# Delta rule's last level applied to the values, later key and query scaling, and two adds of a recurrence stage on swapped engines

## What was changed

In the delta rule the last level of the doubling is no longer built into the inverse. `solve` multiplies the inverse after level 4 by the values; ScalarE copies the result; `pulled` multiplies it by the last level's mask matrix; ScalarE copies; `corrected` multiplies by the inverse again; and VectorE subtracts that from the first result in `settled`, in the place of the copy that ScalarE made. Of the four tiles of keys and queries, only those of heads 0 to 2 are scaled in the short stage; the `Exp` and the scaling of the other two move into the solve stage. In the recurrence stage VectorE adds `k.h` to `k.x` after the rope, and GpSimd then adds the bias row to `k.x`.

```diff
@@ -1072,9 +1072,8 @@
         @block.gpsimd
         def _(pool):
             pool.wait_ge(w.sem, w.loaded)
-            nc.gpsimd.tensor_tensor(k.h, k.h, bc(w.bout, 1, NT), ALU.add).then_inc(s["hb"], 1)
-            pool.wait_ge(s["hb"], 1)
-            nc.gpsimd.tensor_tensor(k.x, k.x, k.h, ALU.add).then_inc(s["xh"], 1)
+            pool.wait_ge(s["xh"], 1)
+            nc.gpsimd.tensor_tensor(k.x, k.x, bc(w.bout, 1, NT), ALU.add).then_inc(s["hb"], 1)
 
         @block.vector
         def _(dve):
@@ -1093,6 +1092,7 @@
             nc.vector.tensor_tensor(w.raw, w.raw, cos, ALU.mult).then_inc(s["rope"], 1)
             dve.wait_ge(s["rope"], 3)
             nc.vector.tensor_tensor(w.raw, w.raw, tmp, ALU.add).then_inc(s["rope"], 1)
+            nc.vector.tensor_tensor(k.x, k.x, k.h, ALU.add).then_inc(s["xh"], 1)
             dve.wait_ge(s["proj"], 1)
             nc.vector.tensor_scalar(shifted, ps[64:128, 2:4, :].rearrange("p a b -> p (a b)"), w.bias[64:128, 1:2], None,
                                     ALU.add).then_inc(s["shift"], 1)
@@ -1106,7 +1106,7 @@
             for jp in range(4):
                 at = (jp % 2) * 256
                 nc.vector.tensor_copy(kkv[:, jp], ps[:, 6 + jp // 2, at:at + 256].rearrange("p (b j t) -> p b j t", b=2, j=2)).then_inc(s["kks"], 1)
-            dve.wait_ge(s["xh"], 1)
+            dve.wait_ge(s["hb"], 1)
             for i in range(NT // 2):
                 dve.wait_ge(s["out"], i + 1)
                 xv = k.x[:, 2 * i:2 * i + 2, :].rearrange("p a b -> p (a b)")
@@ -2615,8 +2615,11 @@
     qk = k.work.take(4, TOK, rows=96)
     mark = k.work.at, r.at
     vf = r.take(3, TOK)
+    root = [None] * 4
+    for n in (1, 3, 0, 2):
+        root[n] = k.work.take(TOK, rows=96)
     z, az, e, lg = [k.work.take(NT, NH0) for _ in range(4)]
-    sq, root = k.work.take(4, TOK, rows=96), k.work.take(4, TOK, rows=96)
+    sq = k.work.take(4, TOK, rows=96)
...
 
         @block.scalar
         def _(act):
-            for n in range(4):
-                act.wait_ge(s["ss"], n + 1)
-                nc.scalar.activation(root[:, n, :], ps[0:96, 2 * n:2 * n + 2, :].rearrange("p a b -> p (a b)"), ACT.Ln,
+            for i, n in enumerate((2, 0, 3, 1)):
+                act.wait_ge(s["ss"], i + 1)
+                nc.scalar.activation(root[n], ps[0:96, 2 * n:2 * n + 2, :].rearrange("p a b -> p (a b)"), ACT.Ln,
                                      bias=1e-6).then_inc(s["logs"], 1)
-            for n in range(4):
-                act.wait_ge(s["logs"], n + 1)
-                nc.scalar.activation(root[:, n, :], root[:, n, :], ACT.Exp, scale=-0.5).then_inc(s["rinv"], 1)
+            for i, n in enumerate((2, 0)):
+                act.wait_ge(s["logs"], i + 1)
+                nc.scalar.activation(root[n], root[n], ACT.Exp, scale=-0.5).then_inc(s["rinv"], 1)
 
         @block.vector
         def _(dve):
-            def unit(n):
-                dve.wait_ge(s["rinv"], n + 1)
-                if n < 2:
-                    nc.vector.scalar_tensor_tensor(qk[:, n, :], root[:, n, :], DH0 ** -0.5, qk[:, n, :], ALU.mult, ALU.mult).then_inc(s["unit"], 1)
-                else:
-                    nc.vector.tensor_tensor(qk[:, n, :], root[:, n, :], qk[:, n, :], ALU.mult).then_inc(s["unit"], 1)
-
-            def copied(j):
-                dve.wait_ge(s["vT"], j + 1)
+            def copied(i, j):
+                dve.wait_ge(s["vT"], i + 1)
                 nc.vector.tensor_copy(vt[:, j, :], ps[:, j, 0:384]).then_inc(s["vc"], 1)
 
-            for j in range(6):
-                copied(j)
-            unit(0)
-            copied(6)
-            copied(7)
-            for n in range(1, 4):
-                unit(n)
-
+            order = (4, 5, 0, 1, 6, 7, 2, 3)
+            for i in range(6):
+                copied(i, order[i])
+            dve.wait_ge(s["rinv"], 1)
+            nc.vector.tensor_tensor(qk[:, 2, :], root[2], qk[:, 2, :], ALU.mult).then_inc(s["unit"], 1)
+            dve.wait_ge(s["rinv"], 2)
+            nc.vector.scalar_tensor_tensor(qk[:, 0, :], root[0], DH0 ** -0.5, qk[:, 0, :], ALU.mult, ALU.mult).then_inc(s["unit"], 1)
+            for i in (6, 7):
+                copied(i, order[i])
...
@@ -2848,10 +2845,14 @@
             def keys(h):
                 if h >= 2:
                     pe.wait_ge(s["T1"], h)
+                if h >= 3:
+                    pe.wait_ge(s["unit"], 1)
                 products(h, 2, front_banks(h)[1]).then_inc(s["KK"], 1)
 
             def queries(h):
                 pe.wait_ge(s["expd"], h + 1)
+                if h >= 3:
+                    pe.wait_ge(s["unit"], 2)
                 products(h, 0, front_banks(h)[0]).then_inc(s["KQ"], 1)
...
@@ -2893,12 +2894,29 @@
                 last.then_inc(s["XX"], 1)
 
             def solve(h):
-                pe.wait_ge(s["R"], nth(h, 5, 5))
+                pe.wait_ge(s["R"], nth(h, 4, 4))
                 for j in range(NT):
                     for half, own in enumerate(halves):
                         last = nc.tensor.matmul(ps[own, 3 * (h % 2), j * DV0:(j + 1) * DV0], Rm[h % 4][own, j, :],
                                                 vt[own, j, h * DV0:(h + 1) * DV0], start=True, stop=True,
                                                 tile_position=(SEQ * half, SEQ * half))
+                last.then_inc(s["Z"], 1)
+
+            def pulled(h):
+                pe.wait_ge(s["Zs"], h + 1)
+                pe.wait_ge(s["Fl0" if h % 2 == 0 else "Fl1"], 6 * (h // 2) + 6)
+                for j in range(NT):
+                    for half, own in enumerate(halves):
+                        last = nc.tensor.matmul(ps[own, 3 * (h % 2) + 1, j * DV0:(j + 1) * DV0], Fl[h % 2][5][own, j, :],
+                                                Wm[h % 2][own, j, :], start=True, stop=True, tile_position=(SEQ * half, SEQ * half))
+                last.then_inc(s["V"], 1)
+
+            def corrected(h):
+                pe.wait_ge(s["Vs"], h + 1)
+                for j in range(NT):
+                    for half, own in enumerate(halves):
+                        last = nc.tensor.matmul(ps[own, 3 * (h % 2) + 2, j * DV0:(j + 1) * DV0], Rm[h % 4][own, j, :],
+                                                Tm[h % 4][own, j, :], start=True, stop=True, tile_position=(SEQ * half, SEQ * half))
                 last.then_inc(s["U"], 1)
 
             def outputs(h):
@@ -2929,7 +2947,7 @@
                 a, b = 2 * pair, 2 * pair + 1
                 n, m = a + 2, b + 2
                 more = pair < 2
-                for l in range(1, 6):
+                for l in range(1, 5):
                     first(a, l)
                     first(b, l)
                     if more and l == 1:
@@ -2950,12 +2968,16 @@
                     second(b, l)
                     if not more and l == 3:
                         turn_outputs(0)
+                solve(a)
+                solve(b)
+                pulled(a)
+                pulled(b)
                 if more:
                     turn(m)
                 else:
                     turn_outputs(1)
-                solve(a)
-                solve(b)
+                corrected(a)
+                corrected(b)
                 outputs(a)
                 outputs(b)
...
@@ -2975,8 +2997,10 @@
                 pool.wait_ge(s["F"], h + 1)
                 if h >= 4 and l == 0:
                     pool.wait_ge(s["U"], h - 3)
-                if h >= 2 and l >= 1:
-                    pool.wait_ge(s["W"], nth(h - 2, l, 5))
+                if h >= 2 and 1 <= l < 5:
+                    pool.wait_ge(s["W"], nth(h - 2, l, 4))
+                if h >= 2 and l == 5:
+                    pool.wait_ge(s["V"], h - 1)
                 nc.gpsimd.tensor_tensor(level_of(h, l), F[h % 2], bc(w.level[:, l, :], 1, NT),
                                         ALU.mult).then_inc(s["Fl0" if h % 2 == 0 else "Fl1"], 1)
 
...
             def copy_w(h, l):
-                act.wait_ge(s["W"], nth(h, l, 5))
+                act.wait_ge(s["W"], nth(h, l, 4))
                 if l >= 2:
-                    act.wait_ge(s["XX"], nth(h, l - 1, 5))
+                    act.wait_ge(s["XX"], nth(h, l - 1, 4))
+                elif h >= 2:
+                    act.wait_ge(s["Us"], h - 1)
                 nc.scalar.copy(flat(Wm[h % 2]), ps[:, 3 * (h % 2), :]).then_inc(s["Ws"], 1)
...
+            for n in (3, 1):
+                nc.scalar.activation(root[n], root[n], ACT.Exp, scale=-0.5).then_inc(s["rinv"], 1)
             for h in range(2):
                 exps(h)
             for pair in range(3):
                 a, b = 2 * pair, 2 * pair + 1
-                for l in range(1, 6):
+                for l in range(1, 5):
                     copy_w(a, l)
                     copy_w(b, l)
                     if pair < 2 and l in (1, 3):
@@ -3037,15 +3065,16 @@
                         roots(pair - 1)
                     if (pair, l) == (2, 4):
                         copy_outputs(0)
```

(89 more changed lines are left out.)

## The program it belongs to

```python
q = l2norm(q) * DK ** (-0.5)
k = l2norm(k)
def step(S, inp):
    qt, kt, vt, gt, bt = inp
    S = S * jnp.exp(gt)[..., None, None]
    v_new = vt - jnp.einsum('bhk,bhkv->bhv', kt, S)
    S = S + bt[..., None, None] * (kt[..., :, None] * v_new[..., None, :])
    o = jnp.einsum('bhk,bhkv->bhv', qt, S)
    return (S, o)
```

```python
a = jnp.tanh(jnp.einsum('btd,sd->bts', x, Wa) + ba)
b = jnp.tanh(jnp.einsum('btd,sd->bts', x, Wb) + bb)
def step(h, ab):
    at, bt = ab
    h = at * h + bt
    return (h, h)
...
return x + jnp.einsum('bts,ds->btd', hs, Wout) + bout
```

## Where the time went without the edit

| | |
|---|---|
| median of three runs | 1426.05 us |
| time of the profiled execution | 1423.53 us |
| span of the profiled execution | 1421.8 us |
| PE busy | 1280.0 us (90%) |
| VectorE (DVE) busy | 792.5 us (56%) |
| ScalarE (ACT) busy | 590.1 us (42%) |
| GpSimd (POOL) busy | 412.9 us (29%) |
| delta-rule solve | about 77 to 210 us of the span |
| recurrence stage | about 422 to 466 us of the span |

### One profiled run, no edit

How to read it: one execution, slowest core, us unless ns; L and a number is a source line. 1 busy time by engine, 2 the same in 40 slices (tenths; PEclk the granted TensorE clock), 3 DMA queues, 4 the chain that set the end, 5 groups by cost and what they waited for, 6 DMA issues and landing times. The chain is left out here.

```text
span 1421.8 us, 30128 instructions
## 1 busy us (share of the span) xinstructions
PE 1280.0 (90%) x12661; PEld 961.6 (68%) x12661; DVE 792.5 (56%) x1490; ACT 590.1 (42%) x1074; POOL 412.9 (29%) x343
## 2 busy tenths in 40 slices
PE   6989998979988998999988889999979878989988
PEld 3478995558976667788857668888765444566555
DVE  5754455653255473633348655888645647964542
ACT  4612234474544474533332431133523353663451
POOL 0153303015741000455520004544102209943000
PEclk9979999989998999999998988999999999999989
DMA  4000003028005000100055080000045310000000
GB/s 113 1 2 4 4 3 120 1 73 154 1 12 189 1 2 1 34 1 1 1 142 170 1 249 1 1 1 2 2 135 162 106 29 1 2 1 30 2 1 30
DMA packets 75350, 63.62 MB, mean 45 GB/s; under 512 B 21320, under 2 KB 73232, under 8 KB 75088
## 3 DMA queue, kind: packets, MB, share of 16 engines
q1 hardware_dynamic: 72400, 58.90, 14.6%
q0 software_dynamic: 768, 2.10, 0.5%
q10 hardware_dynamic: 2048, 0.70, 0.2%
HBM read 53.30 MB, written 8.39 MB: 43 GB/s over the span
## 5 line engine op out<-in xcount | busy, mean ns | idle before, releaser
L1533 POOL TENSOR_TENSOR work<-weights,work 32x512 f32<-32x512 f32 x64 | 85.3, 1332 | 28.0 <-DVE work L1520 24.1
L1847 PE MATMUL ps<-rounded 128*128 128x512 f32 x384 | 91.2, 393 | 2.0 <-POOL rounded L1878 1.0
L1296 POOL TENSOR_TENSOR fixed<-fixed,cross 128x768 f32<-128x768 f32 x32 | 58.9, 1840 | 109.5 <-DVE cross L1245 109.5
L1210 PE MATMUL ps<-rounded 128*128 128x256 f32 x576 | 79.8, 294 | 6.8 <-DVE rounded L1264 4.1
L1847 PEld LDWEIGHTS ps<-rounded 128*128 128x128 f32 x384 | 70.9, 188 | 20.3 <-POOL rounded L1878 5.3
L1210 PEld LDWEIGHTS ps<-rounded 128*128 128x128 f32 x576 | 73.5, 197 | 10.9 <-issue 4.7
L1878 POOL TENSOR_TENSOR rounded<-weights,rounded 128x256 fp32r<-128x256 f32 x32 | 23.6, 757 | 191.3 <-ACT rounded L1896 191.3
L211 PE MATMUL ps<-fixed 128*128 128x128 f32 x160 | 35.9, 351 | 39.8 <-ACT fixed L199 33.1
L1275 ACT COPY cross<-ps 128x256 f32<-128x256 f32 x32 | 11.9, 373 | 115.9 <-PE ps L1219 115.9
L211 PEld LDWEIGHTS ps<-fixed 128*128 128x128 f32 x160 | 20.9, 170 | 53.7 <-issue 20.7
L1769 DVE SCALAR_TENSOR_TENSOR fixed<-ps,work,fixed 128x256 f32<-128x256 f32 x64 | 28.0, 479 | 51.7 <-PE ps L1679 51.7
(11 more groups left out here) (477 smaller groups left out, 3166.4 us busy)
## 6 DMA issues: line engine op xcount, KB each, us to landing
weights<-in_L_ffn_masksT SPq DMA_DIRECT2D x32, 256.0 KB, 5.9
weights<-in_L_ffn_fc_w SPq DMA_DIRECT2D x16, 256.0 KB
weights<-in_L_xattn_Wq SPq DMA_DIRECT2D x2, 2048.0 KB, 9.8
weights<-in_L_xattn_WoT SPq DMA_DIRECT2D x2, 2048.0 KB, 10.7
sorted_in<-work SPq DMA_DIRECT2D x1, 3072.0 KB, 15.6
work<-sorted_in SPq DMA_DIRECT2D x12, 256.0 KB, 2.8
sorted_out<-work SPq DMA_DIRECT2D x12, 256.0 KB, 2.2
weights<-in_L_ffn_Wg SPq DMA_DIRECT2D x8, 256.0 KB, 5.7
```

What stands on the lines that cost most here:

```text
L1210: last = nc.tensor.matmul(seen[:, a, :], m[:, u % 2, c, a, :], of[:, c, part * D:(part + 1) * D], start=c == 0 and n == 0, stop=c == KC - ...
L1296: nc.gpsimd.tensor_tensor(ro[:, v % 2, :, :], ro[:, v % 2, :, :], sn, ALU.add).then_inc(s["roped"], 1)
L1533: last = nc.gpsimd.tensor_tensor(qb[64 + 32 * half:96 + 32 * half, 2 * (u % 2) + e, tok], cs[made, v % 2, :], sn[made, v % 2, :], ALU.add)
L1847: last = nc.tensor.matmul(ps[:, 2 * (n % 2) + i, :], a[:, q % 2, i, c, :], b[:, c, half * BANK:(half + 1) * BANK], start=c == 0 and part = ...
```

## On the chip

The kernel now needs 1.5% less time.

The kernel after took 1405.77 us (median of four runs, 1404.50 to 1410.30) against 1426.84 us for the kernel before in the same comparison: a ratio of 0.985, 95% interval 0.9816 to 0.9884. A second comparison, further down, gave 0.9856 (0.9832 to 0.9879). That is 19 to 21 us, where 10.5 were forecast. The two intervals stand for 16.6 to 26.3 us and 17.2 to 23.9 us. The profiled execution of the kernel after was the slowest of its four.

A forecast was written before the change was run, and what follows sets the result against it. The delta rule was taken as bound by holes in nearly always busy TensorE, the recurrence stage by TensorE idling for VectorE's rope. 2.5 + 2 + 4 + 2, about 10.5 us saved, gave 1415.5 us, range 1409 to 1421.

The forecast's parts named there:

- the last level keeps its count of matmuls: Delta rule's last level: matmuls, ScalarE copies and VectorE subtractions keep their count; only their order differs.
- 4.5 were forecast: Delta rule: 2.5 us from scalings moved behind TensorE's start, plus 2 us from filled holes in the last level.
- The term for the holes: Delta rule, last level: the 1.83 us hole ahead of the next head's turn is filled; 2 us in all.
- a wait of half a microsecond: Delta rule, last level: the first product waits about 0.5 us for the later subtraction.
- The term for the scaling: Start of the delta rule: two of four scalings, 2.35 us, move behind TensorE's start; 2.5 us in the sum.
- the moved scalings as hidden: Delta rule: VectorE's two moved scalings run while TensorE does the decay products, at no cost.
- the clock to return earlier in the work: Start of the delta rule: the 2.3 us saved become up to 3.5 if the half-speed clock recovers earlier.
- 6.1 us for 6: Recurrence stage: 4 us from TensorE no longer idling for the rope, another 2 from faster products behind the hole.
- The lower bound of 1409: Whole kernel: fast end of the forecast range, 1409 to 1421 us.
- The way to a slower time: Last level exposes GpSimd or ScalarE waits, clock drops hit denser work: 1428 us; chances within 0.5% 0.17, slower 0.03.

The follow-up runs named there:

- A second comparison: The kernel after, unchanged, run once more against the kernel before: 1405.73 us, ratio 0.9856.
- two other kernels with the changed delta rule: Kernel after with both recurrence adds on GpSimd: beside VectorE's rope, 1414.16 us, ratio 0.9909; started behind the rope, 1406.00 us, ratio 0.987.

## Afterwards

### Why the gain was twice the forecast

**The main cause is a matrix product that the new last level does not need, and that the prediction did not see.** The prediction said that the last level keeps its count of matmuls. It does behind level 4, with four products per head on either side (before: the last level's two, the solve, the outputs; after: the solve, the mask, the correction, the outputs). But the transposed inverse that the old last level read had to be brought up to date by level 4, with 16 matmuls of 64 x 64 and one VectorE subtraction per head. When the last level works on the values instead, nobody reads it, and `if l < 5` becomes `if l < 4`. The trace shows 96 matmuls fewer, 27.0 us of this product before and 20.2 after. With the product put back into the changed kernel, its result unread, the delta rule took 150.85 us in place of 145.65, which is 5.2 us; against two other kernels with the changed delta rule and, like it, 13.7 us at half clock there, it is 5.3 and 5.8. With the product and its subtraction taken from the old kernel, and nothing else changed (its last level then reads a transposed inverse without level 4), it took 148.62 in place of 157.15.

**The delta rule, then, gained 11.5 us, where 4.5 were forecast.** In steps, each from one kernel to the next: without the product and its subtraction 157.15 to 148.62, 8.5 us, of which about 1.2 is a half-clock stretch in the second pair that only the old kernel's trace has; the new order of the last level to 147.65, 1.0 us; two of four scalings moved behind the start to 145.65, 2.0 us. How the sum is shared depends on the path. With only TensorE's product put back into the changed kernel, 6.3 us of the gain stay; less the 2.0 for the scaling and the 1.2 for the stretch, some 3 us are left for the new order and the missing VectorE subtraction together, which no run parts.

**The term for the holes was too large where it was measured alone.** Filling the hole ahead of the turn of the next head was priced at 1 us for each of two pairs, and nothing was put on the last pair. The two holes did shrink, from 1.83 and 1.90 us to 0.38 and 0.36, but part of that came with the dropped product (1.49 us each with it alone). With the product gone and all four tiles scaled ahead, the new order gave 1.1 us in the first pair and 0.4 in the second, and lost 0.5 in the last: 1.0 us, not 2. In the second pair TensorE now waits 0.40 us for GpSimd's row products, which it did not with the old order; for the loss in the last pair no single wait shows, and its cause stays open. The prediction also allowed for a wait of half a microsecond at the last level's first product. No such wait shows: in the trace of the kernel after, the solve of the first pair starts at 118.91 us, as the last product of level 4 drains, and its two heads take 2.11 us together.

**The term for the scaling was near, with one step missed.** 2.5 us were forecast for two of four scalings moved behind the start; TensorE starts 2.26 us earlier, and with all four tiles scaled ahead of the solve again the stage took 2.0 us more. The prediction took the moved scalings as hidden and allowed for the clock to return earlier in the work. Neither shows: VectorE's moved scaling holds up TensorE's first turn by 0.80 us in the trace after, and 17.1 us stand at half clock with and without the move.

**The recurrence stage came out as forecast, 6.1 us for 6.** The forecast was that GpSimd's two adds, running beside VectorE's rope, slow it down, that TensorE idles for it (4 us), and that its products behind the hole run at half clock for it (2 us). The mechanism was right: beside the adds two operations of 0.69 us took 4.18 and 4.87. TensorE waited 3.99 us for them, and its next products, the key turns, took 3.68 us at half clock in place of 1.97 at full clock, 1.7 us. With the adds put back beside the rope the sublayer took 31.5 us in place of 26.1, both operations had their old lengths, the hole was 4.29 us, and the key turns took 2.90, so the clock's part was 0.9 us there. With both adds left on GpSimd but started behind the rope the sublayer took 26.4. So it is the overlap that costs, and not which engine adds. The three traces with the overlap have 31.5 to 32.3 us for this sublayer, the five without it 25.6 to 26.4. The Trainium skill, SBUF — State Buffer, section "SBUF: two separate sides", says that a VectorE operation with two SBUF inputs and a GpSimd operation that reads SBUF take turns on a shared pair of ports, each holding it for its whole instruction. By that rule the traces agree: the rope's multiply took 4.18 us beside an add of 3.95 us, its add 4.87 beside one of 4.83, and the shift, whose input lies in PSUM, took 1.29 us with GpSimd busy and without. The two adds in the trace of the kernel before:

```profile
422.62 3.95 POOL L1075 TENSOR_TENSOR fixed<-fixed,weights 128x2048 f32<-128x2048 f32 x1 [15.66 <-POOLq L78]
...
426.65 4.83 POOL L1077 TENSOR_TENSOR fixed<-fixed 128x2048 f32<-128x2048 f32 x1
```

**The range missed on the low side.** The two stages account for 17.6 us by the traces. The medians of the two comparisons differ by 21.1 and 19.3 us, and the profiled executions by 13.2 and 16.4. All that stands behind the recurrence's sublayer took 978.8 us before, and 981.0 and 978.2 in two executions after, so the later stages together are not shown to have gained. The rest is not traced to the change: in unchanged code one stretch took 104.9 us in one execution of the changed kernel and 102.0 in another, at mean granted clocks of 0.93 and 0.97. Whether the change shifts such stretches for the better on average stays open. The lower bound of 1409 allowed for neither the product nor this scatter.

**The way to a slower time did not come.** Had the new chain exposed GpSimd or ScalarE, TensorE's waits in the solve would show it. After the change TensorE waits 0.4 us once for GpSimd's row products and 0.4 us once for a copy of ScalarE, where it waited 0.3 before, and these are its only waits for the two in the solve that the trace lists. Nor did a drop of the clock move into denser work there: the delta rule had 20.5 us at half clock before and 17.1 after.

### What to carry to other kernels

When a step of a chain is rewritten, count the products on both sides with the loop bounds of the diff, and ask which results of the steps ahead of it lose their only reader: on an engine that is full, an unread product costs nearly its whole length. Price it from the start of the group to the start of the next: 0.93 to 0.98 us for 16 of these matmuls, 5.6 to 5.9 for six groups, where putting them back cost 5.2 to 5.8. The busy time, 6.8 us, counts the overlap of neighbouring groups twice. Where TensorE idles for a short VectorE operation that takes several times its price, look at what GpSimd does at that moment, and try a wait before moving work. For changes of under half a per cent compare the length of the touched stage in the traces, since the time of the whole run scatters by more.

### What the runs showed of the hardware

- A stretch at half clock is not worth half its length everywhere. At the start of the delta rule, three kernels with the same delta-rule code had 17.1, 13.7 and 13.7 us at half clock and took 145.65, 145.59 and 145.08 us: 3.4 us less at half clock gave 0.06 to 0.57 us, and the two with the same 13.7 us differ by as much. TensorE does not run dense there: it waits 0.80 us for VectorE ahead of the first turn. In the dense second pair a stretch of 3.4 us cost about 1.2, taken as what that pair lost over its neighbours. The Trainium skill, TensorE: Matmul & The Clock Gate, section "Terms", puts the penalty at the throttled time times the missing share of the clock, which for 3.4 us at half clock makes 1.7 us, an estimate by that page. These measurements lie below it, and they decide.
- GpSimd's first add of 2,048 columns took 3.95 us beside the rope and 3.81 with VectorE idle, in the kernel that starts both adds behind the rope. It lost little where VectorE's operations grew sixfold to sevenfold.
- With both adds behind the rope, VectorE's scan of 1,024 columns took 3.05 us, while GpSimd's second add was still running; in the kernel after it took 2.28 us.
